# Down-projections and second norm of a fused Mamba pair + FFN kernel, moved across the step boundary

### Which function is being tuned?

```python
# x: (1, 8192, 512) float32; first 256 columns forward, last 256 reversed in time
def mamba(x, ...):                       # once for each half of the columns
    xh, z = split(x @ in_w.T)            # 512 channels each
    xc = silu(causal_conv4(xh) + conv_b)
    dt, B, C = split(xc @ xproj_w.T)     # 32, 16, 16
    delta = softplus(dt @ dt_w.T + dt_b)
    # 16 states a channel, over all 8192 steps:
    h = h * exp(delta * A) + delta * B * xc
    y = sum(h * C) + xc * D
    return (y * silu(z)) @ out_w.T

x = layernorm(x + concat(mamba(fwd), mamba(bwd)))
h = silu(x @ (w_gate / 127).T) * (x @ (w_up / 127).T)   # 1536 hidden
x = layernorm(x + h @ (w_down / 127).T)
```

### Which lines change?

The third and fourth down-projection of a chunk leave ticks 28 to 31 of the second half and stand in ticks 0 to 5 of the next step's first half, as a part of their own ("tail"); the first and second go two ticks later. The additions to the rows, the second norm's statistics, its application and the store follow (ticks 6, 9 and 12 of the first half). The first norm is applied two ticks later, gate/up jobs 10 and 11 go into ticks 0 and 1 of the second half, the other 22 are spread anew. In a tick TensorE now takes a down-projection ahead of the transposes and the gate/up job. Step 16 (`CH`) takes a tail too, and a step 17 with a tail alone replaces the code behind the loop.

```diff
--- before.py
+++ after.py
@@ -50,13 +50,13 @@
 D_TICK = (18, 20, 23, 25)
 Z_TICK = (10, 14, 22, 30)
 O_TICK = (6, 7)
-NORM1_STATS, NORM1_RSTD, NORM1_APPLY = 8, 9, 11
-NORM2_STATS, NORM2_RSTD, NORM2_APPLY = 1, 2, 4
-TURN_TICK = (13, 9)
-G_TICK = [(0, k) for k in (15, 16, 17, 19, 21, 24, 26, 27, 28, 29, 30, 31)] + \
-         [(1, k) for k in (11, 12, 13, 14, 15, 16, 17, 19, 21, 24, 26, 27)]
-W_TICK = [[(1, 0), (1, 1), (1, 2)], [(1, 3), (1, 4), (1, 5)], [(1, 28), (1, 29), (1, 29)], [(1, 30), (1, 31), (1, 31)]]
-DOWN_TICK = [(1, 3), (1, 6), (1, 30)]
+NORM1_STATS, NORM1_RSTD, NORM1_APPLY = 8, 9, 13
+NORM2_STATS, NORM2_RSTD, NORM2_APPLY = 6, 7, 9
+TURN_TICK = (15, 9)
+G_TICK = [(0, k) for k in (17, 19, 21, 24, 26, 27, 28, 29, 30, 31)] + [(1, 0), (1, 1)] + \
+         [(1, k) for k in (11, 13, 14, 15, 16, 18, 20, 24, 26, 27, 28, 29)]
+W_TICK = [[(1, 2), (1, 3), (1, 4)], [(1, 5), (1, 6), (1, 7)], [(0, 0), (0, 1), (0, 2)], [(0, 3), (0, 4), (0, 5)]]
+DOWN_TICK = [(1, 5), (1, 8), (0, 3), (0, 6)]
 D_HOLD = 2
 
 
@@ -82,12 +82,12 @@
         for b in range(4):
             if D_TICK[b] == k:
                 out.append((k, f"D{b}", "front", None))
-        if TURN_TICK[hh] == k:
-            out += [(k, f"T{2 * hh}", "ffn", None), (k, f"T{2 * hh + 1}", "ffn", None)]
         for tb in range(4):
             for third in range(3):
                 if W_TICK[tb][third] == (hh, k):
-                    out.append((k, f"W{tb}", "ffn", third))
+                    out.append((k, f"W{tb}", "ffn" if tb < 2 else "tail", third))
+        if TURN_TICK[hh] == k:
+            out += [(k, f"T{2 * hh}", "ffn", None), (k, f"T{2 * hh + 1}", "ffn", None)]
         for f, at in enumerate(G_TICK):
             if at == (hh, k):
                 out.append((k, f"G{f}", "ffn", None))
@@ -119,9 +119,13 @@
 def parts_of(c, h, chunks):
     if c < 0:
         return {"front"} if h == 1 else set()
-    if c >= chunks:
-        return {0: {"fin", "ffn"}, 1: {"ffn"}}[h]
+    if c > chunks:
+        return {"tail"} if h == 0 else set()
+    if c == chunks:
+        return {0: {"fin", "ffn", "tail"}, 1: {"ffn"}}[h]
     parts = {"scan"}
+    if c > 1 and h == 0:
+        parts.add("tail")
     if c > 0 or h == 1:
         parts.add("fin")
     if c > 0:
@@ -301,6 +305,7 @@
                 step(c)
             step(CH - 1)
             step(CH)
+            step(CH + 1)
 
         def early(c, n):
             return isinstance(c, int) and c < n
@@ -409,7 +414,7 @@
                         load_rows(u, hh, 1, 1, early(c, 1) and hh == 0)
                     if "front" in parts and k in (28, 29, 30):
                         load_rows(un, qn, *((0, 0), (1, 0), (0, 1))[k - 28], early(c, 0))
-                    if hh == 0 and k == 8 and not early(c, 2):
+                    if "tail" in parts and k == 12:
                         sp.wait_ge(s_norm, (2 * (c - 2) + 2) * TB)
                         sp.dma_start(out[bass.ds((c - 2) * T, T), :].rearrange("(b p) f -> p b f", p=P),
                                      xn[:, :, :]).then_inc(s_stored, 16)
@@ -449,8 +454,6 @@
                     half(c, hh)
 
             over_chunks(sp, step)
-            sp.wait_ge(s_norm, 2 * CH * TB)
-            sp.dma_start(out[(CH - 1) * T:, :].rearrange("(b p) f -> p b f", p=P), xn[:, :, :]).then_inc(s_stored, 16)
             sp.wait_ge(s_stored, 16 * CH)
 
         @block.tensor
@@ -544,7 +547,7 @@
                     for i in range(THIRD):
                         f = THIRD * third + i
                         if tb % 2 == 0:
-                            pe.wait_ge(s_hid, 24 * (c - 1) + FT * (tb // 2) + f + 1)
+                            pe.wait_ge(s_hid, 24 * (c - 1 - tb // 2) + FT * (tb // 2) + f + 1)
                         last = mm(misc[:, j.bank, :], hid[:, f, (tb % 2) * P:(tb % 2 + 1) * P],
                                   down_w[:, f, :], f, FT)
                     if third == 2:
@@ -570,14 +573,14 @@
                     for b in range(4):
                         if D_TICK[b] == k and "front" in parts:
                             dt_proj(b)
+                    for tb in range(4):
+                        for third in range(3):
+                            if W_TICK[tb][third] == (hh, k) and ("ffn" if tb < 2 else "tail") in parts:
+                                down(tb, third)
                     if "ffn" in parts:
                         if TURN_TICK[hh] == k:
                             turn_norm(0)
                             turn_norm(1)
-                        for tb in range(4):
-                            for third in range(3):
-                                if W_TICK[tb][third] == (hh, k):
-                                    down(tb, third)
                         for f24 in range(24):
                             if G_TICK[f24] == (hh, k):
                                 gate_up(f24)
@@ -747,7 +750,7 @@
                         for b in range(4):
                             if Z_TICK[b] + 1 == k:
                                 z_tanh(b)
-                    if hh == 0 and not early(c, 2) and k in (NORM2_APPLY, NORM2_APPLY + 1):
+                    if "tail" in parts and k in (NORM2_APPLY, NORM2_APPLY + 1):
                         norm_apply(1, c - 2, (0, 1) if k == NORM2_APPLY else (2, 3))
                     if "ffn" in parts:
                         if hh == 0 and k in (NORM1_APPLY, NORM1_APPLY + 1):
@@ -764,11 +767,6 @@
                     half(c, hh)
 
             over_chunks(act, step)
-            act.wait_ge(s_rstd, 4 * 2 * CH)
-            for b in range(TB):
-                nc.scalar.activation(xn[:, b, :], xn[:, b, :], ACT.Identity, bias=shift[:, 1, b:b + 1],
-                                     scale=rstd[:, 1, b:b + 1]).then_inc(s_norm, 1)
-
         @block.gpsimd
         def _(pool):
             nc.gpsimd.memset(carry[:, :, :, :], 0.0).then_inc(s_zero, 1)
@@ -841,7 +839,7 @@
                         dbu_of(u, k + LEAD, early(c, 1) and hh == 0)
                     if "front" in parts and k + LEAD >= UNITS:
                         dbu_of(un, k + LEAD - UNITS, early(c, 0))
-                    if hh == 0 and not early(c, 2) and k == NORM2_RSTD:
+                    if "tail" in parts and k == NORM2_RSTD:
                         rstd_steps(1, c - 2)
                     if k == 5 and "fin" in parts:
                         gate_y(u - 1, c - 1 + hh, qn, 3)
@@ -865,7 +863,6 @@
                     half(c, hh)
 
             over_chunks(pool, step)
-            rstd_steps(1, CH - 1)
 
         @block.vector
         def _(dve):
@@ -981,9 +978,11 @@
                         times_c(u, k - 1)
                     if "scan" in parts:
                         scan(k, 1)
-                    if hh == 0 and not early(c, 2) and k == NORM2_STATS:
-                        j = down_out(c - 1, 1, 3)
-                        freed(dve, j)
+                    for tb in range(4):
+                        if DOWN_TICK[tb] == (hh, k) and ("ffn" if tb < 2 else "tail") in parts:
+                            last_down = down_out(c, hh, tb)
+                    if "tail" in parts and k == NORM2_STATS:
+                        freed(dve, last_down)
                         norm_stats(1, c - 2)
                     if k == 3 and "fin" in parts:
                         y_skip(u - 1, qn, 3)
@@ -1010,9 +1009,6 @@
                             if Z_TICK[b] + 1 == k:
                                 z_silu(b)
                     if "ffn" in parts:
-                        for tb in range(3):
-                            if DOWN_TICK[tb] == (hh, k):
-                                down_out(c, hh, tb)
                         for f24 in range(24):
                             if later(G_TICK[f24], 1) == (hh, k):
                                 gate_silu(f24)
@@ -1035,9 +1031,6 @@
                     half(c, hh)
 
             over_chunks(dve, step)
-            j = down_out(CH, 1, 3)
-            freed(dve, j)
-            norm_stats(1, CH - 1)
 
 
 def kernel(**inputs):
```

### Where does the old version spend its time?

One profiled execution on the slowest core, in us unless ns is written; L12 is line 12 of the kernel. 1 busy time (PEld: TensorE's weight loads), 2 busy tenths in 40 slices (PEclk: granted clock), 3 DMA queues, 4 the chain that ended last, 5 costly groups with the idle time before them and its releaser, 6 DMA issues.

```text
span 4905.6 us, 59624 instructions
## 1 busy us (share of the span) xinstructions
PE 3812.8 (78%) x14592; PEld 2158.0 (44%) x14592; DVE 4495.9 (92%) x4653; ACT 2861.3 (58%) x6114; POOL 3675.7 (75%) x2188
## 2 busy tenths in 40 slices
PE   2346978878796887979778696987879688697878
PEld 0013535445353544535445353544535354353556
DVE  3999999999999999999999999999999999999961
ACT  3556566666556556656566656656655665655531
POOL 4777877787787778778778777778778777887731
PEclk6668989999898998989889898988989899898999
DMA  4534544554444544445454354454445454354522
GB/s 127 167 121 137 152 127 151 152 151 129 139 143 135 159 145 130 148 128 157 135 163 139 115 153 128 149 152 149 126 135 152 132 162 143 123 154 125 156 84 79
DMA packets 332329, 680.90 MB, mean 139 GB/s; under 512 B 86848, under 2 KB 88128, under 8 KB 331904
## 3 DMA queue, kind: packets, MB, share of 16 engines
q1 hardware_dynamic: 331904, 676.19, 45.5%
HBM read 583.58 MB, written 92.27 MB: 138 GB/s over the span
## 4 chain that ended last, share of the span: by engine, by line
DVE 42%; PE 35%; issue 13%; SPq 3%; ACT 3%; POOL 1%; DMA 1%; DVEq 1%; ACTq 0%; POOLq 0%
PE misc L462 31%; DVE dA L917 21%; DVE states L927 12%; PE y L462 4%; SPq L394 2%; DVE misc L969 1%; DVE stats L884 1%; ACT dA L618 1%; DMA gate_up_w<-gu_scratch 1%; DVE misc L962 1%; DVE zs L943 1%; DVE hid L949 1%; SPq L375 1%; DVE xc L901 1%; ACT tmp L641 1%
## 5 line engine op out<-in xcount | busy, mean ns | idle before, releaser
L809 POOL TENSOR_TENSOR states<-dd_rep,b_rep 128x1024 f32<-128x1024 f32 x1024 | 2414.2, 2376 | 538.8 <-PE y L462 511.5
L917 DVE TENSOR_TENSOR_SCAN dA<-dA,carry,states 128x512 f32<-128x512 f32 x2048 | 2595.6, 1277 | 40.2 <-ACT dA L618 29.8
L618 ACT ACTIVATE dA<-dd_rep,a_neg 128x512 f32<-128x512 f32 x2048 | 1331.2, 683 | 1167.1 <-DVE states L927 1118.4
L462 PE MATMUL misc<-xnT,gate_up_w 128*128 128x256 f32 x6144 | 1535.9, 410 | 142.6 <-DVE dd L972 76.9
L462 PEld LDWEIGHTS misc<-xnT,gate_up_w 128*128 128x128 f32 x6144 | 1248.3, 207 | 557.9 <-issue 195.0
L927 DVE TENSOR_TENSOR states<-dA,c_rep 128x1024 f32<-128x1024 f32 x1024 | 1233.6, 1205 | 0.0
L462 PE MATMUL y<-states,fold 128*32 128x512 f32 x4096 | 607.0, 718 | 715.2 <-DVE states L927 715.0
L462 PE MATMUL misc<-down_w,hid 128*128 128x512 f32 x1536 | 681.2, 595 | 13.1 <-DVE hid L949 12.7
L462 PEld LDWEIGHTS y<-states,fold 128*32 128x32 f32 x4096 | 119.6, 121 | 1077.5 <-issue 738.7
L462 PE MATMUL misc<-x_in,in_w 128*128 128x512 f32 x1024 | 517.4, 633 | 78.9 <-ACT xnT L711 42.1
L836 POOL TENSOR_TENSOR hid<-hid,up_f 128x256 f32<-128x256 f32 x384 | 279.4, 728 | 260.7 <-DVE hid L949 260.7
(11 more groups left out here) (62 smaller groups left out, 2891.8 us busy)
## 6 DMA issues: line engine op xcount, KB each, us to landing
dd_rep<-dd_scratch SPq DMA_DIRECT2D x4096, 64.0 KB, 2.1
gate_up_w<-gu_scratch SPq DMA_DIRECT2D x384, 512.0 KB, 4.1
dd_scratch<-dd SPq DMA_DIRECT2D x128, 512.0 KB, 5.1
b_rep<-bc_scratch SPq DMA_DIRECT2D x256, 128.0 KB, 2.9
c_rep<-bc_scratch SPq DMA_DIRECT2D x256, 128.0 KB, 2.9
x_in<-xT_dram SPq DMA_DIRECT2D x32, 512.0 KB, 5.1
res<-x_dram SPq DMA_DIRECT2D x16, 1024.0 KB, 5.5
out_dram<-xn SPq DMA_DIRECT2D x16, 1024.0 KB, 4.4
```

The costliest lines, as they stand in the source:

```text
L462: return nc.tensor.matmul(out_, lhsT, rhs, start=(k == 0), stop=(k == n - 1), skip_group_check=True)
L618: nc.scalar.activation(dA[:, k % 2, j, :], dd_rep[:, r, 0, :], ACT.Exp, scale=a_neg[:, hh, BLK * b + r, 2 * p + j:2 * p + j + 1]).then_inc ...
L809: nc.gpsimd.tensor_tensor(states[:, k % SLOTS, :, :], dd_rep[:, r, 1, :].unsqueeze(1).broadcast_to([P, 2, T]), b_rep[:, 2 * p:2 * p + 2, : ...
L917: last = nc.vector.tensor_tensor_scan(dA[:, k % 2, j, :], dA[:, k % 2, j, :], states[:, k % SLOTS, j, :], carry[:, hh, BLK * b + r, n1:n1 ...
```

### How long did it take before?

| | |
|---|---|
| time, median of 3 (us) | 4907.68 (4904.86 to 4911.08) |
| profiled execution's own time (us) | 4907.35 |
| its span in the profile (us) | 4905.6 |
| VectorE busy | 4495.9 us, 92% |
| TensorE busy, matmuls | 3812.8 us, 78% |
| GpSimd busy | 3675.7 us, 75% |
| ScalarE busy | 2861.3 us, 58% |
| DMA, mean rate | 139 GB/s |
| mean granted clock of TensorE, share of full speed | 0.881 |

### Faster or slower?

The kernel now needs 4.4% more time.

The changed kernel takes 5122.12 us (median of 4 runs, 5118.09 to 5131.72) against 4909.38 us for the kernel before in the same comparison: slower by 213 us, ratio 1.0437 with a 95% interval of 1.0419 to 1.0456. The profiled execution has a span of 5118.9 us at a mean granted clock of 0.869 (before: 0.881).

A forecast was written before the change was run, and what follows sets the result against it. VectorE was taken to bound the kernel, busy for 92% of the span. Net about +5.5 us a step, over 14 steps +77 us, plus 15 at the end: 4907.7 + 77 + 15 = about 5000 us, range 4900 to 5045.

The forecast's parts named there:

- the step that failed: Start of second half: counted TensorE's added work by tick 8, about 4 us and 3.5 us; named no wait for weights.
- The waits of the moved third and fourth down-projection: Ticks 0 to 5 of the first half: the same waits again, 1.4 + 2.9 = 4.3 us a step.
- What the freed last ticks give back: Last four ticks of the second half: 1.96 us a step saved, the third down-projection's late result.
- Packing at the start of the second half: Second half to tick 8: more gate/up and a third of a down-projection on TensorE; some 4 us reach VectorE.
- Thinner jobs later: Later ticks: thinner gate/up jobs may give back about 1 us a step.
- The end: Last chunk but one: five thirds, 17 us, no scan covers, ahead of the last output projection; 15 in the sum.
- The case for a faster kernel: Step boundary: moved projections start well ahead, first half adds no wait, freed ticks save 1.96 us and more; 4880 us, chance 0.13.

### Why was the prediction wrong?

**The direction and the place were right, the size was not.** 5000 us was forecast, +92 us, and at most 5045 us; it is 5122 us, +213 us. In one profiled execution of each kernel the waits of VectorE, which bounds the kernel, grew by 212 us: 80.5 us by late weights, 83.5 us by packing at the start of the second half, 66 us by the moved down-projections, less 29.5 us given back where they had stood, 32 us in ticks 16 to 23 of the first half, less 19 us in those of the second, and a small rest. So 164 us of it stand at the start of the second half, and two causes share them about equally.

**The main cause of the miss, and the step that failed: late weights, put at nothing.** The prediction counted TensorE's work in the second half and took it that the work could start. Gate/up job 10 could not: TensorE stood idle for 4.14 us until its weights came, its granted clock fell to 0.50, and the job took 6.29 us in place of 3.72 us, 6.7 us in a step. Its load goes into the buffer that job 7 frees, and stands behind twelve other transfers in SyncE's order. In the kernel before it went out 4.2 us after job 7 had ended and landed in time. With job 7 and the load two ticks later it went out 8.2 us after job 7 had ended, one of the twelve having waited for GpSimd, and TensorE was ready for job 10 after 8.6 us, not after 11.3 us. With that one load issued ahead of them, and nothing else changed, the kernel took 5037.8 us: 84 of the 213 us.

**The waits of the moved third and fourth down-projection: right in sum.** They were said to cost 1.4 + 2.9 = 4.3 us in their new place, as the first and second had done in theirs. Ticks 0 to 8 of the first half went from 3.2 to 69.5 us over 15 steps, 4.4 us a step; the two waits are about 2.2 us each.

**What the freed last ticks give back: right.** 1.96 us a step was said; ticks 30 and 31 of the second half went from 44.8 to 15.3 us, 2.0 us a step. (The 15.3 us left are the wait ahead of the next step's first scan, which was 15.5 us before.) The freed ticks held two down-projections of 10.6 us each, but VectorE had waited for only 2 us of that.

**Packing at the start of the second half: right in kind, too small.** Some 4 us a step was said to reach VectorE from one gate/up job and one third of a down-projection more before tick 8. With the weights on time, waits there are still 152.5 us, 83.5 us above before: 5.6 us a step. VectorE waits 2.0 us for the first output projection and 6.0 us for the second down-projection, whose last third TensorE now takes behind both output projections. Before, these came behind it. The prediction named the shared ticks and charged nothing for that order. With jobs 10 and 11 and the first two down-projections put back, the waits there were 79.5 us.

**Thinner jobs later: half right.** About 1 us a step was to come back. In the second half it did (21.4 to 2.1 us in ticks 16 to 23, 1.3 us a step). In the first half the same ticks went from 20.2 to 52.4 us, 2.1 us a step the other way. The prediction did not follow the norm: moved two ticks later, it moves the transposes and the first gate/up job, in the step shown TensorE stands idle for 6.55 us before the sum of tick 17, and that sum runs at the low clock (3.64 us, not 1.92 us). TensorE's timelines of before and after, from that sum to the gate/up job that VectorE waits for at tick 18:

```profile
2480.07 1.92 PE L462 MATMUL y<-states,fold 128*32 128x512 f32 x16 [1.80 <-DVE states L927]
2481.93 3.65 PE L462 MATMUL misc<-xc,xproj_w 128*64 128x512 f32 x8
2485.51 3.72 PE L462 MATMUL misc<-xnT,gate_up_w 128*128 128x256 f32 x16
```

```profile
2579.12 3.64 PE L465 MATMUL y<-states,fold 128*32 128x512 f32 x16 [6.55 <-DVE states L924]
2582.69 3.67 PE L465 MATMUL misc<-xc,xproj_w 128*64 128x512 f32 x8
2586.29 3.72 PE L465 MATMUL misc<-xnT,gate_up_w 128*128 128x256 f32 x16
```

The kernel that is nearly the move alone (the first two down-projections and jobs 10 and 11 as before, the norm later) has it too: 4981.8 us, 73 us over the kernel before, with 65 us more of waits in these ticks. No run left the norm at its old tick, so that the norm is the cause is read from the timelines and not shown by itself. Nor is the clock's share shown by a run of its own, but the kernel before gives a measure: in five of its 15 steps this sum took 2.5 to 3.2 us, and VectorE then waited 2.2 us at tick 18; in the ten others it took 1.92 us, and VectorE waited 0.5 to 0.6 us. With the load of job 10 early, the first gate/up job at tick 16 took 18 us off those waits and ran at the low clock itself (6.13 us).

**The end: slightly too high.** 15 us were said for the projections that no scan covers (five thirds of 3.5 us had been reckoned, 17 us); the time after the last scan went from 181 to 192 us, +10 us.

**The case for a faster kernel** needed TensorE to start the moved projections so far ahead that nothing waits. In the written order it cannot get further than one third ahead: the y sum of tick 1 stands between the thirds and needs VectorE's last product of the half before.

### What carries over to other kernels?

When a job is moved in a table of ticks, follow what its place sets off elsewhere: here the weight load of a job three places later was tied to it, and where moving it put the load, it went out 8.2 us after its buffer was free and not 4.2 us. Sum an engine's work only after asking whether its inputs are there. And what a full stretch gives back is the wait that it caused (2 us here), not the work taken out of it (21 us), while a stretch with no slack charges much of what is put in: 5.6 us a step here, for a gate/up job and a third of a down-projection, 7.5 us of work.

### What did the runs show of the hardware?

The price of a gap on TensorE was higher than the gap. After 4.14 us without a matmul a gate/up job took 6.29 us and not 3.72 us; after 5.86 us and 5.76 us it took 6.45 us and 6.13 us; after 6.55 us a y sum took 3.64 us and not 1.92 us, each with a granted clock of 0.50 (1.2 GHz) in the stretch where it began. After 2.79 us a gate/up job still took 3.69 us. The length of the gap alone does not decide: in the kernel before, the sums of tick 17 came after 1.8 to 2.3 us of idle time in all 15 steps, and ten took 1.92 us, five 2.5 to 3.2 us. In one of these five the granted clock was 1.00 in the two microseconds before and 0.67 over the sum.

A load stood for 8.2 us behind others in SyncE's order while its slot was free. The Trainium skill, "DMA: Bandwidth & Descriptors", section "Anatomy of one DMA — SWDGE (gpsimd) path", says that a wait for a semaphore happens on the sequencer that issues the transfer, before it is dispatched. The trace agrees: a transfer of B rows was held 0.9 us for GpSimd, and the weight load behind it in SyncE's order, which needed nothing from GpSimd, went out only after it. Most of the 8.2 us was no wait but the issuing of the twelve transfers, 0.35 to 0.5 us for most of them. Put ahead of them, the load went out 0.2 to 1.6 us after its slot had come free.
